# Later split of q's weights, earlier loads of two x tiles, and low parts of k and u read from PSUM

## The diff under test

GpSimd waits for four normalised tiles before it splits q's first two weight tiles. The loads of x tiles 2 and 3 are issued ahead of the load of k's weights. The low parts of k and u are subtracted from the PSUM bank itself, not from its copy in `kv_rows`; that copy is a step of its own, `vcopy`, later in the order, and the bank counts as read only behind it. The low parts of half 0 stand ahead of q's evictions, `ident_r` has a step of its own ahead of them, and `vt 0` stands ahead of `kv 1`. The four first copies of q's tile 0 are issued by SyncE instead of ScalarE.

```diff
-             ("bn", 4), ("bn", 5), ("bn", 6), ("bn", 7), ("stats", 2), ("ln", 2),
-             ("kcopy", 0), ("qevict", 0), ("klo", 0), ("ulo", 0), ("spread", 0), ("qmove", 0), ("qevict", 1)]
+             ("bn", 4), ("bn", 5), ("bn", 6), ("bn", 7), ("stats", 2), ("ln", 2), ("ident",),
+             ("kcopy", 0), ("klo", 0), ("ulo", 0), ("qevict", 0), ("qevict", 1), ("vcopy", 0), ("spread", 0), ("qmove", 0)]
...
-    steps += [("kv", 1), ("vt", 0), ("kcopy", 1), ("klo", 1), ("ulo", 1), ("spread", 1), ("qmove", 1), ("lora", 2)]
+    steps += [("vt", 0), ("kv", 1), ("kcopy", 1), ("klo", 1), ("ulo", 1), ("spread", 1), ("qmove", 1), ("lora", 2), ("vcopy", 1)]
...
-                "kv": lambda half: (u_hi, half + 1),
+                "kv": lambda half: (kv_copied, half + 1),
...
-                    if k == 0 and part == 0:
-                        continue
...
-            load_raw(0)
             load_x(2)
             load_x(3)
+            load_raw(0)
...
-                    nc.scalar.copy(kv_rows[:, cols], aux(step)[0:KV_ROWS, :]).then_inc(kv_copied, 1)
                     nc.scalar.copy(kst[0:QK_ROWS, cols], aux(step)[0:QK_ROWS, :]).then_inc(k_hi, 1)
...
+                elif kind == "vcopy":
...
+                    act.wait_ge(u_lo, half + 1)
+                    nc.scalar.copy(kv_rows[:, cols], aux(("kv", half))[0:KV_ROWS, :]).then_inc(kv_copied, 1)
...
-                elif kind == "qmove" and step[1] == 0:
-                    act.wait_ge(q_hi, 1)
-                    for blk in (0, 2):
-                        for e in range(2):
-                            act.dma_start(q_rows(0, e, blk), q_source(0, e, 0)).then_inc(q_moved[0], 16)
...
-                    dve.wait_ge(kv_copied, half + 1)
+                    wait_filled(dve, ("kv", half))
                     dve.wait_ge(k_hi, half + 1)
-                    nc.vector.tensor_tensor(kst[32:QK_ROWS, cols], kv_rows[32:QK_ROWS, cols],
+                    nc.vector.tensor_tensor(kst[32:QK_ROWS, cols], aux(("kv", half))[32:QK_ROWS, :],
...
-                    dve.wait_ge(kv_copied, half + 1)
+                    wait_filled(dve, ("kv", half))
                     dve.wait_ge(u_hi, half + 1)
                     nc.vector.scalar_tensor_tensor(
-                        out=u_part(1).bitcast(F32R), in0=kv_rows[UPPER:KV_ROWS, cols], scalar=LORA_SCALE,
+                        out=u_part(1).bitcast(F32R), in0=aux(("kv", half))[UPPER:KV_ROWS, :], scalar=LORA_SCALE,
...
+                    if step[1] == "wq" and step[2] < 2:
+
+                        pool.wait_ge(xn_ready, EARLY_TILES)
                     split_low(step)
```

More of the change, by code:

```diff
@@ L918, in _ @@
                                          scale=LORA_SCALE).then_inc(u_hi, 1)
+                elif kind == "vcopy":
+                    half = step[1]
+                    cols = slice(half * HALF, (half + 1) * HALF)
+                    act.wait_ge(u_lo, half + 1)
+                    nc.scalar.copy(kv_rows[:, cols], aux(("kv", half))[0:KV_ROWS, :]).then_inc(kv_copied, 1)
                 elif kind == "qevict" or kind == "q" and step[1] >= 2:
@@ L1034, in _ @@
                     layernorm(step[1])
+                elif kind == "ident":
+                    dve.wait_ge(const_in, 16)
+                    for rows in ROWS:
+                        last = nc.vector.tensor_copy(ident_r[rows, :], ident[rows, rows])
+                    last.then_inc(ident_ready, 1)
                 elif kind == "xlo":
```

## The program it belongs to

```python
xn = _layernorm(x)                       # x: 4 x 256 x 512, float32
q = (xn @ wq).reshape(B, T, 32, 16)      # 32 heads of 16
k = xn @ wk; v = xn @ wv                 # one head of k and v for all
probs = softmax(where(causal, q k^T / 4, -inf))
s = (probs @ v).reshape(B, T, 512) @ wo
h1 = xn @ w1.T + 2 * (xn @ A1.T) @ B1.T  # hidden 1376, rank 16
h3 = xn @ w3.T + 2 * (xn @ A3.T) @ B3.T
f = silu(h1) * h3
f = f @ w2.T + 2 * (f @ A2.T) @ B2.T
out = x + s * silu(f)
```

## Where the time went without the edit

| | |
|---|---|
| time, median of 3 | 326.57 us (326.53 to 327.92) |
| the profiled execution's own time, its span | 326.88 us, 325.1 us |
| PE busy | 310.7 us, 96% |
| DVE busy | 217.6 us, 67% |
| ACT busy | 125.2 us, 39% |
| POOL busy | 133.8 us, 41% |
| share of the chain that ended last: PE, DVE, DMA, SP's queue | 82%, 8%, 3%, 3% |
| PE busy in 0 to 45.1 us | 38.7 us |
| PE busy in 60 to 200 us | 140.0 us |

### One profiled run, no edit

How to read it: one execution, slowest core, us unless ns; L and a number is a source line. 1 busy time by engine, 2 the same in 40 slices (tenths; PEclk the granted TensorE clock), 3 DMA queues, 4 the chain that set the end, 5 groups by cost and what they waited for, 6 DMA issues and landing times.

```text
span 325.1 us, 6967 instructions
## 1 busy us (share of the span) xinstructions
PE 310.7 (96%) x2583; PEld 244.8 (75%) x2583; DVE 217.6 (67%) x768; ACT 125.2 (39%) x201; POOL 133.8 (41%) x127
## 2 busy tenths in 40 slices
PE   7698899999999999999999999998998999999996
PEld 3586678878887877888787788766786768687885
DVE  7966577682867868387686829698875763371554
ACT  3445511505153341515335161546546175552000
POOL 1433272602333350236165336548886222595000
PEclk9989999999999999999999999999999999999999
DMA  6926357120811341072164104824621000120362
GB/s 215 329 100 109 70 100 157 34 68 2 118 50 34 96 73 34 1 136 36 54 97 98 56 0 94 172 68 105 126 69 36 1 4 0 59 72 2 101 192 98
DMA packets 15849, 26.53 MB, mean 82 GB/s; under 512 B 2324, under 2 KB 3700, under 8 KB 15816
## 3 DMA queue, kind: packets, MB, share of 16 engines
q1 hardware_dynamic: 15496, 25.56, 32.8%
q10 hardware_dynamic: 320, 0.52, 0.9%
HBM read 16.83 MB, written 2.10 MB: 58 GB/s over the span
## 4 chain that ended last, share of the span: by engine, by line
PE 82%; DVE 8%; DMA 3%; SPq 3%; issue 2%; ACT 1%; DVEq 0%
PE bank L705 31%; PE bank L814 19%; PE bank_pair L782 5%; PE bank_pair L593 4%; PE bank_pair L595 4%; PE bank_pair L594 4%; PE bank_pair L769 3%; PE bank_pair L733 2%; PE bank_pair L786 2%; SPq L512 2%; PE bank_pair L626 2%; PE bank_pair L766 2%; PE bank_pair L740 2%; DMA ust<-g 2%; DMA g<-in_x 1%
## 5 line engine op out<-in xcount | busy, mean ns | idle before, releaser
L705 PE MATMUL bank<-xsplit,w 64*128 64x512 f32 x1056 | 138.8, 392 | 0.8 <-DVE g L1100 0.8
L705 PEld LDWEIGHTS bank<-xsplit,w 64*128 64x128 f32 x1056 | 103.8, 185 | 13.4 <-issue 1.7
L1116 DVE CUSTOM_DVE_ANT_0 bank_pair<-bank_pair,mask 128x256 f32<-128x256 f32 (+1 forms) x256 | 82.7, 391 | 27.9 <-PE bank_pair L733 26.7
L1236 POOL TENSOR_SCALAR_AFFINE_SELECT p<-p 128x512 f32<-128x512 f32 (+1 forms) x48 | 38.1, 798 | 102.7 <-ACT p L954 102.5
L954 ACT ACTIVATE p<-bank_pair 128x1024 f32<-128x1024 f32 x48 | 48.4, 1026 | 51.3 <-PE bank_pair L766 50.1
L814 PE MATMUL bank<-w,xsplit 64*128 64x512 f32 x336 | 41.7, 390 | 0.3 <-PE bank L814 0.2
L1203 POOL TENSOR_TENSOR w<-raw,w 128x512 fp32r<-128x512 f32 x22 | 28.3, 1292 | 24.4 <-ACT w L867 24.3
L814 PEld LDWEIGHTS bank<-w,xsplit 64*128 64x128 f32 x336 | 32.4, 184 | 6.4 <-issue 1.5
L1116 DVE DVE_READ_ACCUMULATOR2_ANT rowmax<- 128x1 f32 x256 | 35.6, 139 | 0.0
L936 ACT ACTIVATE u_t<-bank 128x512 f32<-128x512 f32 x22 | 13.2, 599 | 48.2 <-PE bank L714 48.1
L1097 DVE SCALAR_TENSOR_TENSOR u_t<-u_t,bank 128x512 f32<-128x512 f32 x22 | 15.0, 683 | 15.1 <-ACT u_t L936 15.1
(11 more groups left out here) (118 smaller groups left out, 428.2 us busy)
## 6 DMA issues: line engine op xcount, KB each, us to landing
raw<-in_w13T SPq DMA_DIRECT2D x22, 256.0 KB, 3.3
stack<-qsplit SPq DMA_DIRECT2D x44, 128.0 KB, 4.5
raw<-in_w2T SPq DMA_DIRECT2D x11, 256.0 KB, 3.0
g<-in_x SPq DMA_DIRECT2D x8, 256.0 KB, 5.2
raw<-in_xT SPq DMA_DIRECT2D x8, 256.0 KB, 3.0
outT<-p SPq DMA_DIRECT2D x7, 256.0 KB, 2.0
raw<-in_wq SPq DMA_DIRECT2D x4, 256.0 KB, 5.2
stack<-mrow SPq DMA_DIRECT2D x64, 4.0 KB
```

What stands on the lines that cost most here:

```text
L705: mm = pe.matmul(bank[2 * half + w][:, :], w13[rows, t % 2, w, w_part, c * P:(c + 1) * P], x_parts(c, half)[m_part][rows], start=not strai ...
L1116: last = nc.vector.tensor_tensor_reduce(out=scores, in0=scores, in1=m, scale=1.0, scalar=-3.0e38, op0=ALU.add, op1=ALU.max, accum_out=out)
L1236: nc.gpsimd.affine_select(out=v, in_=v, compare_op=ALU.is_ge, fill=0.0, base=0, pattern=[[0, nh], [1, P]], channel_multiplier=-1).then_inc ...
```

## Timing with the edit

New time over old: 0.9935, so faster.

The changed kernel takes 324.75 us (median of 14 runs, 322.99 to 327.11) against 326.94 us (14 runs, 325.67 to 328.18) for the kernel before: ratio 0.9935, 95% interval 0.9915 to 0.9954. By that ratio it is faster by about 2.1 us. The profiled execution took 324.88 us, its span 323.1 us against 325.1. In the first 45.1 us TensorE was busy 40.0 us, before 37.7 (not 38.7, as the table of the profile before has it).

The account below looks back on a forecast made before the run. TensorE, busy 96% of the span, bounds most of the kernel; the change acts in the first 45 us. Terms of 3.2, about 0.3 and up to 0.6 us were given as 3.3 us: 323.3 us, range 321.6 to 325.2.

Parts of the forecast that it names:

- VectorE held by GpSimd: Normalising x tiles 2 and 3: with q's weight split held back, lnv 1.27 to 0.17 us, pair 1.91 to 1.00; 2.0 us earlier.
- The clock of the head: TensorE's clock, granted 0.50 from 14.70 to 17.30 us: with less idle time the fall could shrink, worth up to 0.6 us.
- The spread of k and u: Copies of k and u, first half: start near 22 us, plus 7.4, release near 29.4; TensorE there at about 30; gives 3.2 us.
- All should reach the end: From the head to the kernel's end: the whole summed gain of 3.3 us should reach the end.
- the strongest way to the other side: First scores wait for q's six copies, issued behind the spread on one queue; first units queue on VectorE: 327.5 us.
- The queueing on VectorE that was feared: At the first scores, part of the way to 327.5 us: the first units queue up on VectorE.
- The second half's further 0.3 us: Second half: a further 0.3 us or so, its 0.58 us row copy leaving the path, release still bound by transfers.
- The reordering of k, u and q: k's low part before q's eviction, no wait for row copy: bound by tiles 4 to 7, 1 to 2 us earlier, less collision.
- k's weights, forecast to land 0.9 us later: Loads in the head: k's weights land about 0.9 us later, absorbed by the wait for q's weights.

## Looking back

### Why the prediction was right, and where its sum went wrong

The forecast was 323.3 us, a gain of 3.3, with a range of 321.6 to 325.2; 324.75 was measured, a gain of 2.1. Direction and range held. The main cause of the gain is GpSimd's wait for four normalised tiles before it splits q's weights: that line alone, on the kernel before, took the time from 326.61 to 323.94 us. The main cause that the gain is no larger is the copies of q's first tile behind those of k and u on SyncE's queue: with four of the six issued by ScalarE again, the changed kernel took 323.3 us, ratio to before 0.9894 (0.9878 to 0.991) against 0.9935 (0.9915 to 0.9954). The steps in between missed in both directions, so that the time still fell inside the range is in part luck.

**VectorE held by GpSimd: right, in mechanism and in size.** The forecast read a tiny operation of 1.27 us and a pair of tile operations of 1.91 us, beside GpSimd's split of q's weights, as held by it, and expected 0.17 and 1.00 and a gain of 2.0 us. Measured: 0.16, 1.00 and 2.1 us; the same two durations with the wait alone. The Trainium skill, "SBUF — State Buffer", section "Who interferes with whom", says that a VectorE instruction in a mode with two ports, or with two SBUF inputs while GpSimd reads SBUF, contends with GpSimd for a pair of ports that only one of them can hold, and that the order of issue decides which one waits. The traces agree for the tiny operation, which has two SBUF inputs: issued at 10.24 us, it ended at 11.51 us, right where the first of GpSimd's two operations (2.51 us from 10.20 on) would end. They agree for the low parts of x, which read one operand from PSUM: they ran beside the same split at 2.54 us for four, 2.47 before. The pair of tile operations lost 0.91 us beside the second GpSimd operation; waiting for all of it, to 12.71 us, would have cost 1.17, so for these the traces show a hold, but not one in full.

**The clock of the head: right in direction, mis-sized.** The forecast gave at most 0.6 us for the stretch from 14.70 us in which TensorE was granted half its clock. It rose to 1.00, and the last pass of k and u came 3.6 us earlier: 2.1 from VectorE, about 1.5 from the clock and the gaps around it. TensorE, without its wait for u, was then through with the work ahead of the first hidden tile's last matmul at 28.13 us, before at 31.95, where about 30 was forecast. But with the reordering in the kernel the clock fell again from 37 us on, for as much as it had lost in the head before (about 1.7 us each time, an estimate from the granted clock of the windows), so by this estimate the end kept nothing of it.

**The spread of k and u: right in start, mis-sized behind it.** The spread is the seven transfers that copy k and u to other partitions, and the last of them releases that matmul. A start near 22 us was forecast and 22.27 measured. The release was put 7.4 us behind it, as before, at 29.4; it came 6.1 behind, at 28.38. In the kernel before, ScalarE had q's copies in flight beside u's, and with them back on ScalarE it was 7.45 us again; with GpSimd's wait alone, where they are in flight too, it was 6.40, so what they cost u's copies is not a fixed price. At 28 us the change was ahead by 4.8 us, where 3.2, or 3.8 with the clock, had been forecast. That larger lead had no effect on the first scores, which waited for q's copies.

**"All should reach the end": this step failed.** The gain was summed at the release by u's copies in the first half of the tokens and at u's copies for the second half, and the first attention scores between them, which need all six copies of q's first tile, were left out of the sum. They stood only in the sentence on the strongest way to the other side, at 327.5 us, the cost of more than the whole gain. Measured, TensorE waited 2.64 us for the last copy, issued at about 30.2 us and landed 5.2 us later, so the lead fell from 4.8 to 2.8 us. Behind that wait the granted clock fell to 0.50 from 38 to 40 us (mean 0.80 over 36.7 to 45.1, 1.00 before), and the lead fell to 1.9 us, which is what the span kept: 2.0. With four copies issued by ScalarE there was no wait for q and no fall of the clock. The last matmul of the hidden tile in the second half then waited 1.48 us for u's copies, which is why that kernel won only 1.4 us more. The queueing on VectorE that was feared did not show: TensorE was busy all 8.40 us from 36.7 on.

The sum itself doesn't add up either: its terms are 3.2, 0.3 and up to 0.6 us, which gives 3.5 to 4.1, and the 3.3 stands there without a reason for the difference.

**The second half's further 0.3 us: not seen.** In the change the last matmul of the second half's hidden tile came at 43.13 us without a wait; it is bound by TensorE at the lower clock, no longer by transfers, so a shorter path to the copies had nothing to give.

**The reordering of k, u and q, with the low parts read from the bank,** was given what the 3.2 us hold beyond VectorE's 2.0, about a third of the gain. Alone it measured 326.16 against 326.61 us, ratio 0.9989 (0.9969 to 1.001). It starts k's spread 2.3 us earlier, removes TensorE's wait for u in the first half, and makes a wait for q of 0.80 us in its place. Nor is it shown to add anything to GpSimd's wait: the wait alone measured 323.94 us (ratio 0.9903 to 0.9943), and everything together, with q's copies on ScalarE, 323.3 (0.9878 to 0.991), intervals that overlap.

That ScalarE's issues help is in keeping with the Trainium skill, "DMA: Bandwidth & Descriptors", section "Issuing engines are not separate DMA queues": several engines issuing save only the sequencer's time, and the transfers interleave on the same DMA engines. Both halves show here: six issues of about 0.6 us took 3.83 us of one queue, and with the copies interleaved u's last one released TensorE 0.3 us (with GpSimd's wait alone) to 1.3 us (with q's copies back on ScalarE) later behind its spread's start.

**What is open.** The order of the loads of x and of k's weights was not told apart from no effect: with the old order the changed kernel took 325.55 us, ratio 0.996 (0.9943 to 0.9977), an interval that overlaps the change's. k's weights, forecast to land 0.9 us later and to hold nothing up, were rounded 0.8 us later (7.67 us, before 6.90), and the first pass over q's weights still started no later (10.08, before 10.18). That the wait for q brings the clock's fall rests on the profiled executions: both with the wait of 2.64 us had a fall right behind it, and those with q's copies on ScalarE or with GpSimd's wait alone, whose waits there are 1.53 us or less, had none. Three runs of the changed kernel without a profile had no fall (0.999 and 322.99 to 323.64 us), and what they waited is not on record.

### What to carry to other kernels

When a stage is made faster, list every consumer that the freed engine meets next, in its order, and find for each the transfer it waits for and the queue that issues it; the sum is made at each of them and the smallest gain goes on. A small operation that takes eight times its usual time beside another engine's long one is a hold to be removed by order, and here one wait did it. Taking an issue off an engine that is idle at that moment and putting it behind seven others on one queue can cost more than the reordering brings: here about 1.4 us, against 0.4 us, not clear of noise, for the reordering alone.

### What was not expected of the hardware

- A wait of TensorE of 2.64 us was followed by a granted clock of 0.50, which cost about 1.4 us more. Where the fall sets in differs: in the changed kernel it came after TensorE was busy again (1.00 in 35.7 to 36.7, 0.69 in 36.7 to 38.0, 0.50 in 38 to 40), in the changed kernel with the old order of loads, behind the same wait, the clock was at 0.50 when TensorE started again. Waits of 1.53 and 1.48 us brought no fall (1.00 from 28 to 45 us with q's copies on ScalarE).
- The scatter of the changed kernel goes with this: of its 14 runs the three with a mean granted clock of 0.999 took 322.99 to 323.64 us, the nine at 0.993 to 0.995 took 324.29 to 326.02, the two at 0.989 and 0.990 took 325.77 and 327.11. Only one of the 14 has a profile, so where the clock fell in the others is not shown.
- The same seven copies released TensorE 6.1 us after the first issue when alone (in the changed kernel with either order of loads), and 6.4, 7.4 and 7.45 us in three kernels in which four copies of q were in flight beside them.
